# Hardware loops of an attention stage and a feed-forward stage written out as 32 bodies in a row

## What was changed

In both stages `run` no longer has the hardware loop: Python's loop calls the 32 bodies one behind the other. In every body n is a constant, and so are the counts of the waits and the addresses that depend on it. The flags of the bodies (has_next, has_next2, has_prev) have the values that they had.

```diff
@@ -435,13 +435,8 @@  (attention stage; the feed-forward stage at -1094 has the same)
         def run(eng, start, body):
 
             start()
-            body(0, 0, True, True, False)
-            body(0, 1, True, True, True)
-            with eng.Fori(1, NB // 2 - 1) as half:
-                body(half, 0, True, True, True)
-                body(half, 1, True, True, True)
-            body(NB // 2 - 1, 0, True, False, True)
-            body(NB // 2 - 1, 1, False, False, True)
+            for n in range(NB):
+                body(n // 2, n % 2, n + 1 < NB, n + 2 < NB, n > 0)
```

## What the kernel has to compute

```python
mod = (_silu(c) @ wmod).reshape(B, 6, 1, -1)          # shift, scale and gate of both stages
h = _layernorm(x) * (1 + ca) + sa
x = x + ga * _L0_attn_ref(h, ...)
h = _layernorm(x) * (1 + cb) + sb
x = x + gb * _L0_ffn_ref(h, ...)

# attention
q = silu(x @ wq);  k = sigmoid(x @ wk);  v = x @ wv;  f = 1 - k
# per token, with q and k turned by theta = cumsum(sign(f - 0.5)) * pi:
S = S * f[..., None] + k[..., None] * v[..., None, :]
o = einsum('bhk,bhkv->bhv', q * scale, S)
out = _layernorm(o * sigmoid(x @ wg1 @ wg2)) * norm_w @ wo

# feed-forward
xr = mu_r * x + (1 - mu_r) * x_prev;  xk = mu_k * x + (1 - mu_k) * x_prev
out = sigmoid(xr @ W_r.T) * (square(relu(xk @ W_k.T)) @ W_v.T)
```

## Baseline

| what | before |
|---|---|
| time, median of 3 runs (lowest to highest) | 2035.38 us (2033.67 to 2038.63) |
| profiled execution: time / span | 2037.72 us / 2036.0 us |
| mean granted TensorE clock | 0.975 |
| TensorE matmul (PE) busy | 1922.2 us (94%), 23233 instructions |
| TensorE weight load (PEld) busy | 1688.9 us (83%), 23233 instructions |
| VectorE (DVE) busy | 1474.5 us (72%) |
| ScalarE (ACT) / GpSimd (POOL) busy | 692.4 us (34%) / 502.6 us (25%) |
| instruction queue q8 | 191 packets, 3.13 MB |

### Profiler output for the unedited kernel

The page is one execution under the profiler, slowest core; times in us unless marked ns, Lnnn a source line. Parts: engine busy times, 40 slices in busy tenths (PEclk is TensorE's granted clock), DMA queues, the critical chain, the costliest instruction groups (busy, mean ns, idle before and its releaser), DMA issues. The chain is left out here.

```text
span 2036.0 us, 56532 instructions
## 1 busy us (share of the span) xinstructions
PE 1922.2 (94%) x23233; PEld 1688.9 (83%) x23233; DVE 1474.5 (72%) x2900; ACT 692.4 (34%) x1279; POOL 502.6 (25%) x536
## 2 busy tenths in 40 slices
PE   5799999999999999999999999998799999999998
PEld 1688888888888888898988988897688888888887
DVE  4376666766667666676666766675789999999986
ACT  2233333323223332233333333332343444444433
POOL 2101211112111112111111111120144444455544
PEclk9799999999999999999999999999899999999999
DMA  6100010000010000100001000001111111111111
GB/s 237 63 2 23 26 40 23 23 23 23 33 33 23 23 23 23 44 23 23 23 23 44 23 23 23 23 33 33 63 53 52 62 62 62 62 60 53 62 52 42
DMA packets 42595, 84.51 MB, mean 42 GB/s; under 512 B 2308, under 2 KB 2840, under 8 KB 42392
## 3 DMA queue, kind: packets, MB, share of 16 engines
q1 hardware_dynamic: 38008, 73.42, 10.2%
q10 hardware_dynamic: 4384, 7.87, 1.1%
HBM read 47.72 MB, written 33.55 MB: 40 GB/s over the span
## 5 line engine op out<-in xcount | busy, mean ns | idle before, releaser
L148 POOL TENSOR_TENSOR ln_rs<-ln_ve,mhalf 128x2 f32<-128x2 f32 x64 | 73.7, 1151 | 1010.6 <-DVE ln_ve L143 1010.6
L705 DVE TENSOR_TENSOR Tot<-Tot 128x256 f32<-128x256 f32 (+2 forms) x192 | 47.4, 247 | 179.5 <-PE lvl L929 126.0
L849 PE MATMUL bank<-hT_hi,wq_hi 128*128 128x256 f32 x512 | 157.9, 308 | 9.8 <-POOL hT_lo L491 9.8
L849 PE MATMUL bank<-hT_lo,wq_hi 128*128 128x256 f32 x512 | 150.5, 294 | 0.0
L849 PE MATMUL bank<-hT_hi,wk_hi 128*128 128x256 f32 x512 | 150.2, 293 | 0.0
L849 PE MATMUL bank<-hT_hi,wq_lo 128*128 128x256 f32 x512 | 149.5, 292 | 0.0
L154 DVE TENSOR_SCALAR xn<-xs,ln_mv,ln_rs 128x512 f32 (+1 forms) x128 | 124.4, 1013 | 31.9 <-POOL ln_rs L148 31.9
L1304 PE MATMUL bank<-xk_hi,fk_hi 128*128 128x256 f32 x512 | 144.3, 282 | 0.7 <-DVE xk_lo L1238 0.7
L849 PE MATMUL bank<-hT_lo,wk_hi 128*128 128x256 f32 x512 | 143.8, 281 | 0.0
L849 PE MATMUL bank<-hT_hi,wk_lo 128*128 128x256 f32 x512 | 143.8, 281 | 0.0
L1304 PE MATMUL bank<-xk_hi,fk_lo 128*128 128x256 f32 x512 | 143.6, 281 | 0.0
(11 more groups left out here) (196 smaller groups left out, 5868.3 us busy)
## 6 DMA issues: line engine op xcount, KB each, us to landing
xs<-in_L_attn_x SPq DMA_DIRECT2D x32, 512.0 KB, 4.1
x_scratch<-xs SPq DMA_DIRECT2D x32, 512.0 KB, 2.8
xs<-x_scratch SPq DMA_DIRECT2D x32, 512.0 KB, 3.6
out<-xs SPq DMA_DIRECT2D x32, 512.0 KB, 2.8
mod_raw<-in_L_wmod SPq DMA_DIRECT2D x4, 1024.0 KB, 11.2
ffn_raw<-in_L_wmod SPq DMA_DIRECT2D x2, 1024.0 KB, 23.9
raw_q<-in_L_attn_wq ACTq DMA_DIRECT2D x1, 1024.0 KB, 9.3
raw_k<-in_L_attn_wk ACTq DMA_DIRECT2D x1, 1024.0 KB, 14.3
```

The lines of the kernel that those rows point to most:

```text
L148: pool.tensor_tensor(out=ln["rs"][:, :], in0=ln["ve"][:, :], in1=mhalf[:, :], op=ALU.pow).then_inc(ln["rstd"], 1)
L705: dve.tensor_tensor(out=Tot[:, off2:off2 + cnt2], in0=t[:, :, 0], in1=t[:, :, 1], op=ALU.mult)
L849: last = pe.matmul(dst, lhs(a, s), rhs(b, s), start=(t == 0), stop=(t == len(terms) - 1))
```

## A guess before measuring

The prediction took TensorE as the bound, matmul filling 94% of the span. Taking 77.7 us off 2035.4 us for the attention stage's jumps, and nothing elsewhere, gave 1957.7 us; it predicted 1957 us, 8 times in 10 between 1948 and 1972.

## Timing with the edit

Change in run time: -3.7%.

| what | before | after |
|---|---|---|
| time, median of 4 runs | 2035.91 us | 1959.01 us (1956.89 to 1961.76) |
| ratio | | 0.9629, 95% interval 0.9613 to 0.9645 |
| span of the profiled execution | 2036.0 us | 1955.0 us |
| TensorE matmul busy | 1922.2 us (94%) | 1894.0 us (97%) |
| mean granted TensorE clock | 0.975 | 0.990 |

The account below looks back on a forecast made before the run.

Parts of the forecast that it names:

- the jump back of the attention loop: Attention stage, TensorE: 28 bodies at 39.8 us instead of 42.6 save 77.7 us, 52.7 us of it waits at 13 jumps.
- Slower clock behind a gap: Attention stage: the rest of the saving beside the waits, about 25 us, is the slower TensorE behind each gap.
- The feed-forward stage gives nothing: Second stage: no gain, as TensorE needs 17.7 us from body 2 to 3 and 17.8 us over the jump.
- Why it gives nothing: Second stage: TensorE still has queued products while the jump is taken, so removing it gains nothing.
- Register arithmetic: Waits and addresses from registers: removing it gains nothing, since body 2 has it and runs as fast as TensorE's products allow.
- VectorE stands the shorter body: Attention stage: VectorE, at 72%, has about 11 us of waits in each body and should stand the shorter one.
- The way to the other side: Both stages: fetches for straight code stop TensorE twice for 2.0 us in 60 bodies, adding 240 us, about 2200 us; given little.

## Review

### Why the prediction was right in its sum and half right in a reason

**What the change removed.** The main cause of the 76.9 us is the jump back of the attention loop on TensorE. At each of 13 jumps TensorE stood twice, for about 2 us each time, while its instructions were brought in again, and then ran at a lower granted clock for a while. By the two profiled executions 52.7 us of gaps and 28.2 us of slower products went away, 80.9 of the 81.0 us by which the span fell. With 6 jumps in place of 13 the time was 1995.8 us (one run), and with none 1959.0: 6.1 us a jump. The prediction read the price from the kernel itself, by setting the 28 bodies of the loop (42.6 us each) against the first of them, which no jump precedes (39.8 us). This gave 77.7 us, and after the change the bodies take 39.8 us.

**Slower clock behind a gap.** The forecast had about 25 us for it as what the bodies' lengths left over beside the gaps; the busy time of the same products fell by 28.2 us. In a pass of the loop before, the body behind the jump had a mean granted clock of 0.92 and the other one 1.00, where 1.00 is 2.4 GHz. Behind the 13 jumps TensorE ran for 54.6 us in all at the other level, 1.2 GHz, of which half, 27.3 us, is lost against full speed; after the change there is no such stretch in these bodies.

**The feed-forward stage gives nothing.** Right: it keeps 17.7 to 17.8 us a body, and with only the attention stage written out the kernel took 1959.1 us.

**Why it gives nothing.** This is the step that was only half right. The prediction said that TensorE still has queued products in the feed-forward stage while the jump is taken. That does hide a jump: with 14 feed-forward bodies in a pass, so that instructions had to come in again, the jump cost at most 0.3 us, and once TensorE had to wait for its own last product before it, 5.4 us with a gap of 3.93. But in the kernel before there was no such fetch to hide. From 1523.0 us, in body 3, to the end of the feed-forward loop no instruction packet came at all, and with nothing queued the jump of the two-body loop cost 0.4 to 0.6 us: no more than that was left for the queue. The size of the pass decides first. The same attention stage, with its level products cut so that a pass has 1368 products and weight loads and not 2488, showed no gap at any of its 13 jumps, 22 instruction packets in the whole kernel in place of 191, and equal bodies of 38.5 us. Anyone who had trusted the queue alone would have expected gaps there.

So a jump is dear where both hold: the pass is too long to stay on the chip, and little is queued when it is taken. That little is queued in the attention stage is read from the trace and not from a run that changed it: at its 13 jumps an instruction packet starts 0.7 to 1.4 us before TensorE runs out of products, and the first product behind the jump starts 2.7 to 3.2 us after the packet. At the feed-forward jump that cost at most 0.3 us the first product behind it also starts 2.9 us after the packet, but queued products lasted as long.

The Trainium skill, "Runtime: NRT & Kernel Launch", section "Instruction fetch mechanics", bears on the first half: it gives TensorE an instruction memory of 128 KiB, or 2048 instructions, refilled in blocks of 16 KiB or 256 instructions, and says that a taken branch to a target outside the current window of two pages must wait for a DMA. The packets here are 16 KB too, and the long pass does wait. A window of two such blocks does not fit the short pass, whose 1368 products and weight loads fill more than five of them and were not brought in again; the measurement decides. The two sizes of pass, 1368 and 2488, lie on the two sides of 2048; where between them the border is, no run here shows. On the second half the Trainium skill's "Advanced Engine Details and Errata", section "Engine Queue Depths", gives TensorE a queue of 64 entries; no run here shows that number, only that the queue hid a gap of 3.93 us.

**Register arithmetic.** The forecast took nothing for it. A kernel with loops of 14 bodies, where all counts and addresses of 28 bodies still come from registers, has attention bodies of 39.8 us, the same as with constants.

**VectorE stands the shorter body.** The forecast said that VectorE would keep up with bodies of 39.8 us. Right: it is busy for 28.5 us of a body's 39.8, as it was of the longer one, and TensorE has no new wait for it.

**The way to the other side.** It was feared that straight code must bring in new instructions for every body, at 2 us a stop. It does bring them in, about one packet every 21 us in the feed-forward stage and 184 in all, and no stop came of it: a packet takes about 1.1 us, and between body 2 and body 30 of the attention stage TensorE has no wait at all. In these runs only a jump made TensorE wait for one.

### What to carry to other kernels

In this kernel a hardware loop on the engine that sets the time costs by the jump, not by the body or by its registers. Look at the first operation behind the jump for idle time that nothing releases, and compare the loop's mean body with its first one: the difference times the number of bodies is what writing it out gives, the slower clock included. Where the pass is short enough that the instruction queue is silent during the loop, or enough products are queued ahead of the jump, there is nothing to gain; where it is not, more bodies to a pass lower the cost with the number of jumps (6 in place of 13: 1995.8 us), and a shorter pass may remove all of it with the loop kept.

### What the runs showed of the hardware that was not expected

- A loop can bring in more instructions than straight code: 191 packets of 16 KB before, 184 after. In 28 bodies of the attention stage it was 166 against 138, as every pass brings in its code again and some packets beyond; the feed-forward loop of two bodies brings in nothing behind its first pass.
- A jump to code that is not on the chip makes two gaps of about 2 us in the attention stage, 41 products apart (1.92 and 2.47 us at one of them), not one. A packet starts with each: one 0.7 to 1.4 us ahead of the first gap, one within 0.5 us of the start of the second. In the feed-forward stage, with nothing queued, it was one gap of 3.93 us. There the second packet came 0.5 us after the first product behind the jump as well, but its products are longer, which is probably why no second gap followed; no run tests this.
- A jump to code that is still there, with nothing queued, costs 0.4 to 0.6 us.
- From the start of the packet to the first product behind the jump it takes about 3 us: 2.7 to 3.2 us at the 13 attention jumps of before, 2.75 and 2.9 us at the two feed-forward jumps over 14 bodies. Queued products that lasted 2.9 us hid it; 0.7 to 1.4 us of them did not.
